# Matrix build of a graph network: the edge weight moved into the low comparison, and two of each eight stores moved to ScalarE's queue

## The diff under test

The weight becomes the second operation of VectorE's low comparison, so that `pick_lo` carries it. ScalarE's third pass and its semaphore are gone. SyncE's queue issues stores 0 to 5 of each batch; ScalarE's queue issues stores 6 and 7 of batch q - 4 after the Relu of batch q. The table of rows is laid out anew, first the words for SyncE and then those for ScalarE.

```diff
+WORDS = BATCH // 2
+SP_ROWS = USES // 2 - USES // BATCH
+SP_LOAD, ACT_LOAD = 2, 6
...
+        def place(word, u):
+
+            row = nc.s_assert_within(word >> 9 if u % 2 else word & (PACK - 1), 0, NWIN + CRING - 1,
...
+            return adj_d.rearrange("(n p) l -> n p l", p=P)[bass.ds(row, 1), :, :].rearrange("a p l -> (a p) l")
...
+                def store(q):
+
+                    if q % ACT_LOAD == 0:
+                        words[:] = v["load_numbers"](act, use_rows[0:1, SP_ROWS + q:SP_ROWS + q + ACT_LOAD], TOP_WORD)
+                    act.wait_ge(s_run, (q + 1) * BATCH)
+                    for u in range((q + 1) * BATCH - 2, (q + 1) * BATCH):
+                        act.dma_start(place(words[q % ACT_LOAD], u), run[:, u % CRING, :]).then_inc(s_out[u % CRING], 16)
...
                     nc.scalar.activation(pick_hi[:, q % SETS, :, :], off[:, q % 2, :, :], ACT.Relu, scale=-1.0,
                                          bias=one[:, 0:1]).then_inc(s_near, 1)
-                    act.wait_ge(s_near, q + 1)
-                    for i in range(BATCH):
-                        u = q * BATCH + i
-                        nc.scalar.activation(pick_hi[:, q % SETS, i, :], pick_hi[:, q % SETS, i, :], ACT.Copy,
-                                             scale=weight[:, u:u + 1]).then_inc(s_hi, 1)
+                    if q >= SETS:
+                        store(q - SETS)
+                for q in batches[-SETS:]:
+                    store(q)
...
-                    pe.wait_ge(s_hi, u + 1)
+                    pe.wait_ge(s_near, u // BATCH + 1)
...
-                    nc.vector.tensor_scalar(pick_lo[:, u % LRING, :], iota_lo[:, :], lo[:, u:u + 1], None,
-                                            ALU.is_equal).then_inc(s_lo, 1)
+                    nc.vector.tensor_scalar(pick_lo[:, u % LRING, :], iota_lo[:, :], lo[:, u:u + 1], weight[:, u:u + 1],
+                                            ALU.is_equal, ALU.mult).then_inc(s_lo, 1)
...
-                for u0 in range(0, USES, 16):
-                    words = v["load_numbers"](sp, use_rows[0:1, u0 // 2:u0 // 2 + 8], (NWIN + CRING) * (PACK + 1))
-                    for u in range(u0, u0 + 16):
...
+                for q0 in range(0, USES // BATCH, SP_LOAD):
+                    n = SP_LOAD * (WORDS - 1)
+                    words = v["load_numbers"](sp, use_rows[0:1, q0 * (WORDS - 1):q0 * (WORDS - 1) + n], TOP_WORD)
+                    for q in range(SP_LOAD):
+                        for i in range(BATCH - 2):
+                            u = (q0 + q) * BATCH + i
+                            to = place(words[q * (WORDS - 1) + i // 2], u)
+                            sp.wait_ge(s_run, u + 1)
+                            sp.dma_start(to, run[:, u % CRING, :]).then_inc(s_out[u % CRING], 16)
...
-            last.step(nc.vector.scalar_tensor_tensor(v["use_rows"][:, :], two[:, :, 1], float(PACK), two[:, :, 0], ALU.mult, ALU.add))
+            packed = v["spare"][:, 0:USES // 2]
+            last.step(nc.vector.scalar_tensor_tensor(packed, two[:, :, 1], float(PACK), two[:, :, 0], ALU.mult, ALU.add))
+            packed = packed.rearrange("a (g w) -> a g w", w=WORDS)
+            last(nc.vector.tensor_copy(v["use_rows"][:, 0:SP_ROWS].rearrange("a (g w) -> a g w", w=WORDS - 1), packed[:, :, 0:WORDS - 1]))
+            last(nc.vector.tensor_copy(v["use_rows"][:, SP_ROWS:USES // 2], packed[:, :, WORDS - 1]))
+            last.wait()
```

More of the change, by code:

```diff
@@ L57 @@
 PACK = 512
+WORDS = BATCH // 2
+SP_ROWS = USES // 2 - USES // BATCH
+SP_LOAD, ACT_LOAD = 2, 6
+assert USES % (BATCH * ACT_LOAD) == 0 and USES % (BATCH * SP_LOAD) == 0
 EVEN = 16
@@ L914, in build_adjacency @@
         batches = range(USES // BATCH)
-        names = ("s_off", "s_near", "s_hi", "s_lo", "s_prod", "s_run", *(f"s_score{i}" for i in range(SCORES)), *(f"s_out{i}" for i in range(CRING)))
+        TOP_WORD = (NWIN + CRING) * (PACK + 1)
+        def place(word, u):
+            row = nc.s_assert_within(word >> 9 if u % 2 else word & (PACK - 1), 0, NWIN + CRING - 1,
+                                     skip_runtime_bounds_check_because="it is the number of a range or of a spare place")
+            return adj_d.rearrange("(n p) l -> n p l", p=P)[bass.ds(row, 1), :, :].rearrange("a p l -> (a p) l")
+        names = ("s_off", "s_near", "s_lo", "s_prod", "s_run", *(f"s_score{i}" for i in range(SCORES)), *(f"s_out{i}" for i in range(CRING)))
         with ExitStack() as ps, stage(*names) as (
-                (s_off, s_near, s_hi, s_lo, s_prod, s_run, *rest), block):
+                (s_off, s_near, s_lo, s_prod, s_run, *rest), block):
             s_score, s_out = rest[0:SCORES], rest[SCORES:]
@@ L930, in distances @@
                     ins.then_inc(s_off, 1)
+                words = []
+                def store(q):
[4 more added lines that the diff above has]
+                        act.dma_start(place(words[q % ACT_LOAD], u), run[:, u % CRING, :]).then_inc(s_out[u % CRING], 16)
                 distances(0)
```

## The program it belongs to

```python
for l in range(3):
    msgs = edge_weight[:, None] * h[col]
    pooled = segment_sum(msgs, row, num_segments=3125) + h
    hid = relu(bn(pooled @ W1[l] + b1[l]))
    h = relu(bn(hid @ W2[l] + b2[l]))
...
msgs = edge_vals[:, None] * x[edge_src]
x = segment_sum(msgs, edge_dst, num_segments=3125)
```

## The kernel as it stood

| | before |
|---|---|
| median of 3 runs | 3632.98 us |
| the profiled execution's own time | 3632.51 us |
| its span | 3630.8 us |
| mean granted TensorE clock | 0.845 |
| first pass of ScalarE in the matrix build | 217.1 us |
| first and last running sum of VectorE (start) | 224.5 and 836.3 us |
| first and last store's issue | 225.2 and 846.6 us |
| GpSimd's gathers in this stage (start) | 217.8 to 737.0 us |

### Profiler output for the unedited kernel

How to read it: one execution, slowest core, us unless ns; L and a number is a source line. 1 busy time by engine, 2 the same in 40 slices (tenths; PEclk the granted TensorE clock), 3 DMA queues, 4 the chain that set the end, 5 groups by cost and what they waited for, 6 DMA issues and landing times. The chain is left out here.

```text
span 3630.8 us, 44341 instructions
## 1 busy us (share of the span) xinstructions
PE 2790.2 (77%) x8778; PEld 1653.6 (46%) x8778; DVE 1598.7 (44%) x5003; ACT 1248.1 (34%) x3705; POOL 1294.1 (36%) x1396
## 2 busy tenths in 40 slices
PE   5666667771676667699989998999799976766663
PEld 5455555551333333444544464455555653333331
DVE  4258887876566666500020002000512235555556
ACT  0169999990566666300030003001411132000002
POOL 0347777701677777200010000000000004777773
PEclk9978888885876676799999999999899986667766
DMA  1334544442433333253424342431233313333332
GB/s 60 92 92 135 142 134 135 138 135 71 119 106 106 106 106 106 80 166 127 138 83 143 119 159 66 138 123 55 84 119 109 114 40 95 105 104 105 105 105 84
DMA packets 283608, 394.58 MB, mean 109 GB/s; under 512 B 50641, under 2 KB 198715, under 8 KB 283067
## 3 DMA queue, kind: packets, MB, share of 16 engines
q1 hardware_dynamic: 225008, 273.25, 23.0%
q0 software_dynamic: 58176, 119.09, 12.6%
q10 hardware_dynamic: 264, 0.43, 0.0%
HBM read 296.59 MB, written 96.02 MB: 108 GB/s over the span
## 5 line engine op out<-in xcount | busy, mean ns | idle before, releaser
L499 POOL DMA_INDIRECT gathered_sums<-node_table,src_of_use x440 | 417.4, 949 | 1273.7 <-PEq L505 1140.0
L1077 PE MATMUL dense<-adj_tiles,acc 128*128 128x512 f32 (+1 forms) x2100 | 811.0, 548 | 7.7 <-DMA adj_tiles<-adjacency 7.7
L1077 PEld LDWEIGHTS dense<-adj_tiles,acc 128*128 128x128 f32 x2100 | 399.4, 190 | 414.1 <-issue 288.4
L955 PE MATMUL adj<-pick_lo,pick_hi 128*128 128x200 f32 x1632 | 439.3, 417 | 182.2 <-ACT pick_hi L944 117.4
L511 PE MATMUL total_g<-gathered_sums,select_sums 128*128 128x256 f32 x880 | 378.4, 553 | 181.6 <-DVE select_sums L519 87.0
L1628 PE MATMUL total<-gathered,select 128*128 128x260 f32 x880 | 369.0, 538 | 168.1 <-DVE gathered L1643 88.6
L1605 POOL DMA_INDIRECT gathered<-z_table,src_of_use x440 | 418.7, 952 | 190.9 <-issue 91.1
L955 PEld LDWEIGHTS adj<-pick_lo,pick_hi 128*128 128x128 f32 x1632 | 344.0, 236 | 277.7 <-ACT pick_hi L944 196.7
L984 POOL DMA_INDIRECT big<-src_scores,big x416 | 393.6, 946 | 164.9 <-issue 126.2
L1589 ACT ACTIVATE gathered<-gathered,xT 128x65 f32<-128x65 f32 x1320 | 361.8, 339 | 187.1 <-DMA gathered<-z_table,src_of_use 183.6
L1167 DVE COPY xT<-dense 128x512 f32<-128x512 f32 (+1 forms) x42 | 26.4, 628 | 857.5 <-PE dense L1083 857.5
(11 more groups left out here) (270 smaller groups left out, 2380.0 us busy)
## 6 DMA issues: line engine op xcount, KB each, us to landing
adjacency<-run SPq DMA_DIRECT2D x816, 100.0 KB
adj_tiles<-adjacency SPq DMA_DIRECT2D x60, 1280.0 KB
adj_tiles<-adjacency SPq DMA_DIRECT2D x45, 960.0 KB
rows_of_matrix<-adjacency SPq DMA_DIRECT2D x20, 1280.0 KB
rows_of_matrix<-adjacency SPq DMA_DIRECT2D x15, 960.0 KB
gathered<-z_table,src_of_use POOLq DMA_INDIRECT x440, 2.8
gathered_sums<-node_table,src_of_use POOLq DMA_INDIRECT x440, 2.8
big<-src_scores,big POOLq DMA_INDIRECT x416
```

Source lines behind the costliest of these rows:

```text
L499: pool.indirect_dma_start(gathered[:, u % RING, 0:D], None, node_d, bass.IndirectOffsetOnAxis(ap=src_of_use[:, u:u + 1], axis=0)).then_inc ...
L955: nc.tensor.matmul(sums[u % BANKS][:, 0:WLO], pick_hi[:, n, i, :], pick_lo[:, u % LRING, :], start=True, stop=True).then_inc(s_prod, 1)
L1077: last = nc.tensor.matmul(sums[(j % 2) * KC + f][:, 0:n], acc[:, t, f * P:(f + 1) * P], a_buf[:, k % ABUF, t % TSET, 0:n], start=t == 0, s ...
```

## Measured

The edit saved 2.9% of the run time.

The changed kernel takes 3528.72 us (median of 4 runs, 3525.42 to 3530.41) against 3632.32 us before: ratio 0.9713, 95% interval 0.9696 to 0.973, 104 us less. The profiled execution took 3530.41 us, its span is 3528.7 us.

What follows compares the result with a forecast made beforehand. VectorE and TensorE were to pace the matrix build: 0.61 us a use plus remaining waits, taken as 0.67, so 545 us instead of 625 us, 80 us less. That gave 3553 us, range 3520 to 3600.

Steps and rivals of the forecast that it cites:

- Three limits: ScalarE's 6.0 us a batch, SyncE's 0.764 us a store, VectorE waiting for both: Matrix build before: ScalarE busy 6.0 of a batch's 6.1 us, SyncE pacing stores at 0.764 us, VectorE idle 96.0 us.
- SyncE keeps 612 stores, at most 468 us at 0.764 us: SyncE's queue in the matrix build after the change: 612 stores remain, taking at most 468 us.
- ScalarE 5.0 us a batch with two stores: ScalarE in the matrix build: loses 2.45 us a batch, gains about 1.4 us for two stores; 510 us in all.
- The prediction's way to the other side: ScalarE's in-order queue holds store pairs, VectorE's comparison grows 0.15 us a use: stage 640 us, kernel 3650 us; slower 0.05.
- The low comparison keeps its 343 ns: VectorE's low comparison in the matrix build: a second operation on the same 200 elements leaves its 343 ns unchanged.
- 0.61 us a use plus waits, I take 0.67: 545 us instead of 625: Matrix build: VectorE's 0.61 us a use plus remaining waits gives 0.67 us a use, 80 us less.
- TensorE: Matmuls in the matrix build: 356.1 us for 648 uses, 0.55 us a use; expected to set the pace together with VectorE.
- All of the stage lies on the path, since the next one waits for its stores: End of the matrix build: the next stage waits for its stores, so the whole stage counts in the kernel's time.

## Looking back

### Why the prediction was right, and by how much it was off

The forecast was 3553 us (3520 to 3600), a gain of 80 us; measured were 3528.72 us, 104 us less.

**The main cause.** Two limits lay almost level in the matrix build, and the change removed both. SyncE's queue took 12.2 us per 16 stores, of which about 2.6 us went into reading and checking eight words of the row table; ScalarE's three passes took 5.85 us per 8 uses, 11.7 us per 16. VectorE, which sets the pace now, takes 10.0 us per 16. With the weight moved and the stores left alone the kernel took 3631.05 us (ratio 0.9998, 0.9989 to 1.0008). With only the range check taken out of SyncE's table read, which relieves the queue about as much as the split (10.2 us per 16 uses against 10.1), it took 3605.43 us. With both, and no second queue, it took 3532.46 us (0.9726, 0.971 to 0.9743), nearly the whole of the change's gain. So neither part's gain can be read from its own row.

**"Three limits: ScalarE's 6.0 us a batch, SyncE's 0.764 us a store, VectorE waiting for both."** Right, and this carried the direction. The cue was the stretch after ScalarE had finished, in which 34 stores still took 25.97 us. Two sizes were off: ScalarE's batches came 5.83 us apart on average, as the 6.0 us add up passes that overlap (without effect), and the stage took 629.5 us (217.1 to 846.6 us), where the prediction has 620 us in one place and 625 us in the other.

**"SyncE keeps 612 stores, at most 468 us at 0.764 us."** This failed: the 612 stores took 517 us (222.7 to 739.8 us), 0.85 us each, and from 300 us on the queue never stood idle, as each store was issued 1.2 us or more after its sum was done. A store costs 0.58 us of the queue; the rest belongs to the table, and that part did not shrink with the stores. Six words are checked instead of eight, but the load itself became slower: its median went from 532 to 1298 ns (911 ns for the loads that start at a multiple of four words of the table, 1592 ns for the others). The Trainium skill, "DMA: Bandwidth & Descriptors", section "Latency and other measured facts", gives about 600 ns as the floor of such a load; the loads of the kernel before go somewhat below it (522 ns at the least), and those of the kernel after are all above it. So SyncE needs about 10.1 us per 16 uses (11 steps of 0.57 us, one of 3.6 us with the table read, and 0.24 us for long issues), level with VectorE's 10.03. That the failed bound cost nothing was luck: at the 0.61 us a use that the prediction gave VectorE, 9.8 us per 16, this queue would probably have held the sums, as it did with the gathers and the second operation left out, where it took 9.9 us per 16 uses and VectorE waited 28.1 us for stores.

**"ScalarE 5.0 us a batch with two stores."** Too high as work, and without effect: ScalarE now waits 143.4 us for VectorE's sums in all. Issues and register work run largely beside the passes: with the stores split and the third pass kept, ScalarE's passes were still busy 94.7% of the time, and a batch took 0.3 us longer than before, not 1.4. The prediction's way to the other side, pairs of stores held behind ScalarE's passes, is what that run shows: the pairs came 8 to 12 us after their sums, and it took 3641.32 us in a single run. With the third pass gone they come 0.9 us after, most often.

**"The low comparison keeps its 343 ns."** This failed: its mean went to 381 ns. The time hardly suffered, as before it was a mixture: 318 ns alone and about 430 ns where the record of a gather of GpSimd ended within it. The comparison with two operations takes 378 ns with or without a gather. With one operation again (the weight left out) the kernel took 3531.19 us, no less. The Trainium skill, "SBUF — State Buffer", section "Who interferes with whom", says that VectorE's two-port modes and GpSimd exclude each other on a shared pair of ports. The lengthening of the one-operation form at the gathers' ends, and its absence when 400 of 416 gathers were left out, agree; but a comparison wholly inside the 0.94 us of a gather takes 308 to 322 ns (408 of them in the run with one operation), so the two don't exclude each other for the whole of a gather. Which mode either form runs in no run here shows.

**"0.61 us a use plus waits, I take 0.67: 545 us instead of 625."** The mis-sized term. Step and waits together came to 0.632 us a use from first to last sum, and from the first comparison to the last store the stage took 525 us (215.0 to 739.8 us), 20 us less than forecast; the 625 us were short of the 629.5 us in the trace by another 5. These 25 us are the miss. The step itself was 0.627 us, 0.02 us more than the 0.61 us, with the longer comparison. The forecast kept 0.06 us a use for waits that don't all go; VectorE waited 3.8 us in 515 between first and last sum, under 0.01 us a use. The 22 issues of over 0.5 us on SyncE's queue cost VectorE almost nothing by themselves, since the ring of 16 slots covers them as long as the queue's mean pace, long issues included, is not slower than VectorE's.

**TensorE.** It was put at 0.55 us a use and no limit, which held, and its clock rose: the granted clock was 0.82 to 0.88 while TensorE stood idle for 132.4 us ahead of its matmuls (from 346 us to the end of the stage), waiting for ScalarE's passes and for VectorE's sums, and 1.00 once VectorE fed it evenly; its matmuls shrank from 418 to 370 ns. No run shows that this gained time. The Trainium skill, "TensorE: Matmul & The Clock Gate", part 1, on the clock gate, has the low level as the default that activity releases; the trace agrees, with 91.67 us busy of 100 at 1.00 against 75.44 at 0.82.

**"All of the stage lies on the path, since the next one waits for its stores."** True before, where the next stage started 2.8 us after the last store; behind the change no longer quite. After the change the last store is issued at 739.8 us and the next stage starts at 746.5 us; with one operation the stores were 3.6 us earlier and the next stage started at 747.4 us. With 400 of the gathers left out it started at 733.2 us, 2.9 us after the last store. With the gathers, in these kernels, it started 10.7 to 11.5 us after the last of them ended (735.8 and 735.9 us). That GpSimd's gathers and what follows them hold the barrier fits this; the trace doesn't name what released it.

### What to carry to other kernels

When two resources are within a few per cent, test the removal of each alone and of both: here the two gave 1 and 27 us alone and 100 us together. A DMA queue has a pace like an engine: divide a stretch in which it is never idle by its stores, then split off what comes once per table read, since that part doesn't shrink when stores move away. Here 21% of the queue's time was reading and checking row numbers, and with the weight moved, dropping the check was worth as much as a second queue. For a producer in a ring, compare mean rates with long issues included; a single long issue inside the ring's depth doesn't count.

### What the runs showed of the hardware that was not expected

- A one-operation comparison of 128x200 f32 on VectorE takes 318 ns alone and about 430 ns when the record of an indirect DMA of GpSimd ends within it (all 372 comparisons of 0.4 us or more in the run with one operation); the one with a second per-partition scalar has a median of 378 ns in either case. Their means under one gather per 1.25 us are nearly the same (369 and 381 ns).
- The time of a table load into an engine's registers depends on where in the table it starts. SyncE's loads of six words alternate: with the change, those that start at a multiple of four words from the table's beginning have a median of 911 ns, the others 1592 ns. ScalarE's loads alternate alike (1220 and 1992 ns). In the kernel before, VectorE's queue later loads five words at a time, and every load that starts at a multiple of four words takes 586 to 632 ns, and every other one 1180 to 1209 ns. SyncE's loads of eight words, all from a multiple of four, took 532 ns in that kernel. A second queue reading the same table isn't needed for a slow load: with the stores split and the third pass kept, SyncE's load at 230.7 us took 1438 ns, and ScalarE's queue first read the table at 243.3 us. What the number of words adds wasn't tried apart from the start. The two lines are of that kernel, first of its window from 228 to 244 us, then of the whole span.

```profile
L477 SPq TENSOR_LOAD <-rows_of_two_uses x1: 1438/1438/1438, 230.7 to 230.7; - x1
...
L477 ACTq TENSOR_LOAD <-rows_of_two_uses x17: 847/1452/1849, 243.3 to 832.0; - x17
```

- Checking a loaded word against its range costs SyncE's queue 0.25 us a word together with the register work of the check: 8 words, 2.0 us in each 12.2. Without the check the step with the table read fell from 3.2 to 1.2 us (median, with the weight moved).
